# The norm ahead of the spectral block, formed in two passes by tile in place of scaling, multiplying and adding

### What does this kernel compute?

```python
def _L1_conv_ref(x, g1, be1, g2, be2, w1, b1, w2, b2, fc1_w, fc1_b, fc2_w, fc2_b):
    residual = x
    h = layernorm(x, g1, be1)      # (x - m) / sqrt(v + eps) * g + b, over 192 channels
    h = afno2d(h, w1, b1, w2, b2)  # rfft2, block-diagonal complex layers, irfft2, + its input
    h = h + residual
    ...
```

### What does the change do?

The statistics part of `norm_chunk` becomes a function of its own, `norm_stats`, which all norms still use. For ln3 alone, the scaling (four instructions that subtract the mean and multiply by the root) and the two whole-chunk instructions that multiply by the gain row and add the shift row give way to two groups of four instructions. The first computes (y - mean) * gain row and does not wait for the root. The second waits for the root and computes that times root plus shift row. The waits for `h1` to be free now stand ahead of the second group.

```diff
--- before.py
+++ after.py
@@ -81,7 +81,7 @@
         eng.wait_ge(sem, count)
 
 
-def norm_chunk(dve, nc, src, stats, mv, rstd, dst, sem, n, dst_free, beside_root=lambda: None):
+def norm_stats(dve, nc, src, stats, mv, rstd, sem, n):
 
     dve.nop(nofuse=True)
     for t in range(CT):
@@ -94,6 +94,11 @@
     ins.then_inc(sem["mean"], 1)
     dve.wait_ge(sem["mean"], n + 1)
     nc.vector.tensor_scalar(rstd[:, 0, :], mv[:, :, 1], EPS, None, ALU.add).then_inc(sem["var"], 1)
+
+
+def norm_chunk(dve, nc, src, stats, mv, rstd, dst, sem, n, dst_free, beside_root=lambda: None):
+
+    norm_stats(dve, nc, src, stats, mv, rstd, sem, n)
     beside_root()
     dve.wait_ge(sem["rstd"], n + 1)
     dst_free()
@@ -1607,16 +1612,20 @@
                     lo_of_hidden(c, up0, tiles)
                 mlp_sum(c, up0, x1b_ok, lambda: wait_used(dve, r3_ok, c))
                 dve.wait_ge(up0["sum"], c + 1)
-                norm_chunk(dve, nc, y_sb, stats, mv, rstd, xh2[1], ln3, c, lambda: None)
-
-                dve.wait_ge(ln3["out"], c + 1)
+                norm_stats(dve, nc, y_sb, stats, mv, rstd, ln3, c)
+                for t in range(CT):
+                    ins = nc.vector.scalar_tensor_tensor(out=xh2[1][:, t, :], in0=y_sb[:, t, :], scalar=mv[:, t, 0:1],
+                                                         in1=rows[0:T, 1, :], op0=ALU.subtract, op1=ALU.mult)
+                ins.then_inc(h1_mul, 1)
+                dve.wait_ge(h1_mul, c + 1)
+                dve.wait_ge(ln3["rstd"], c + 1)
                 wait_used(dve, fw_ps, c)
                 wait_used(dve, r3_ok, c)
-                nc.vector.tensor_tensor(h1[:, :, :], xh2[1][:, :, :],
-                                        rows[0:T, 1:2, :].to_broadcast([T, CT, C]), ALU.mult).then_inc(h1_mul, 1)
-                dve.wait_ge(h1_mul, c + 1)
-                nc.vector.tensor_tensor(h1[:, :, :], h1[:, :, :],
-                                        rows[0:T, 2:3, :].to_broadcast([T, CT, C]), ALU.add).then_inc(h1_ok, 1)
+                for t in range(CT):
+                    ins = nc.vector.scalar_tensor_tensor(out=h1[:, t, :], in0=xh2[1][:, t, :],
+                                                         scalar=rstd[:, 1, t:t + 1], in1=rows[0:T, 2, :],
+                                                         op0=ALU.mult, op1=ALU.add)
+                ins.then_inc(h1_ok, 1)
 
             chunks(block0)
```

### Where does the old version spend its time?

The page is one execution under the profiler, slowest core; times in us unless marked ns, Lnnn a source line. Parts: engine busy times, 40 slices in busy tenths (PEclk is TensorE's granted clock), DMA queues, the critical chain, the costliest instruction groups (busy, mean ns, idle before and its releaser), DMA issues.

```text
span 1093.7 us, 35778 instructions
## 1 busy us (share of the span) xinstructions
PE 1020.2 (93%) x15498; PEld 720.9 (66%) x15498; DVE 856.6 (78%) x1744; ACT 701.1 (64%) x1003; POOL 146.5 (13%) x118
## 2 busy tenths in 40 slices
PE   5978698999999999999999999999988989998998
PEld 3555155766767676777777767777657776785665
DVE  4869687989999999999999999999626765132564
ACT  4766076777878787777777777777774543231654
POOL 4530002900000000000000000000024454000111
PEclk9975599999999999999999999999999999999999
DMA  4797889466666565656656566656400100222221
GB/s 121 201 233 205 296 161 166 75 116 106 108 102 115 93 112 94 109 98 108 98 102 105 102 106 104 104 87 98 71 23 1 46 23 24 56 65 71 79 88 55
DMA packets 87970, 112.80 MB, mean 103 GB/s; under 512 B 14333, under 2 KB 80194, under 8 KB 87621
## 3 DMA queue, kind: packets, MB, share of 16 engines
q1 hardware_dynamic: 87783, 110.49, 51.2%
q10 hardware_dynamic: 30, 0.02, 0.0%
HBM read 86.82 MB, written 23.21 MB: 101 GB/s over the span
## 4 chain that ended last, share of the span: by engine, by line
PE 74%; DVE 11%; DMA 6%; ACT 4%; issue 3%; POOL 2%; SPq 0%; DVEq 0%; ACTq 0%
PE ps L1083 38%; PE ps L1242 18%; PE ps L1078 14%; DVE mx_p L1543 2%; DVE stage_lo L1512 2%; DVE xh L101 2%; ACT hid_f L1010 2%; POOL rstd L109 2%; DVE stats L88 1%; PE ps L1096 1%; DMA qv<-m_d 1%; DMA m_d<-mneg 1%; PE ps L1189 1%; ACT hid L1004 1%; DMA xin<-in_x 1%
## 5 line engine op out<-in xcount | busy, mean ns | idle before, releaser
L1543 DVE TENSOR_REDUCE mx_p<-ps 128x1 f32<-128x464 f32 (+1 forms) x1080 | 608.5, 629 | 40.3 <-PE ps L1083 30.4
L960 ACT ACTIVATE prob<-ps 128x768 f32<-128x768 f32 x648 | 495.9, 810 | 190.8 <-PE ps L1083 190.1
L1083 PE MATMUL ps<-kc,qc 112*32 112x464 f16 (+1 forms) x4320 | 462.8, 370 | 7.8 <-issue 3.4
L1083 PE MATMUL ps<-qv,ka 113*32 113x384 f16 x5184 | 405.1, 327 | 15.5 <-DMA qv<-m_d 10.4
L1242 PE MATMUL ps<-prob,v_ext 128*32 128x384 f32 x2592 | 293.7, 486 | 4.2 <-issue 3.4
L1083 PEld LDWEIGHTS ps<-qv,ka 113*32 113x32 f16 x5184 | 215.3, 97 | 91.5 <-issue 33.1
L1083 PEld LDWEIGHTS ps<-kc,qc 112*32 112x32 f16 x4320 | 174.7, 95 | 106.0 <-DVE mx_p L1543 26.9
L1242 PEld LDWEIGHTS ps<-prob,v_ext 128*32 128x32 f32 x2592 | 117.4, 110 | 19.0 <-issue 5.5
L1078 PE MATMUL ps<-xnt_all,w_up 96*128 96x384 f16 x432 | 75.0, 326 | 2.8 <-ACT hid_f L1010 2.8
L1078 PE MATMUL ps<-w_dn,hid 128*96 128x192 f16 (+1 forms) x756 | 68.2, 249 | 6.7 <-DVE hid L1598 4.4
L1078 PEld LDWEIGHTS ps<-w_dn,hid 128*96 128x96 f16 (+1 forms) x756 | 63.7, 114 | 12.0 <-issue 6.1
(11 more groups left out here) (109 smaller groups left out, 839.1 us busy)
## 6 DMA issues: line engine op xcount, KB each, us to landing
qv<-rel_d SPq DMA_DIRECT2D x216, 144.0 KB
qv<-kq_d SPq DMA_DIRECT2D x108, 216.0 KB
qc<-rel_d SPq DMA_DIRECT2D x22, 216.0 KB, 4.2
xin<-in_x SPq DMA_DIRECT2D x12, 288.0 KB, 3.7
kq_d<-khl SPq DMA_DIRECT2D x24, 144.0 KB, 2.8
q_h<-kq_d SPq DMA_DIRECT2D x9, 288.0 KB, 4.8
q_w<-qw_d SPq DMA_DIRECT2D x9, 288.0 KB, 6.9
rel_d<-stage_hi SPq DMA_DIRECT2D x4, 648.0 KB, 10.7
```

Source lines behind the costliest of these rows:

```text
L960: nc.scalar.activation(prob[:, s4(p, s), :].rearrange("p (a b) -> p a b", a=2), ps[:, 3 + 2 * (s % 2):5 + 2 * (s % 2), 0:CW], ACT.Exp).the ...
L1083: ins = nc.tensor.matmul(ps[c:c + 32, bank, 0:w], l[:, c:c + 32], r, start=True, stop=True, tile_position=(0, c))
L1543: nc.vector.tensor_reduce(mx_p[:, q * GT + k // MP, k % MP:k % MP + 1], ps[:, slot, 0:min(MW, N - k % MP * MW)], AX, ALU.max).then_inc(uni ...
```

### How long did it take before?

| | |
|---|---|
| median of 3 | 1100.19 us (1096.81 to 1101.25) |
| profiled execution: its time, its span | 1095.46 us, 1093.7 us |
| granted TensorE clock, mean | 0.966 of full speed |
| PE busy | 1020.2 us (93%) |
| VectorE (DVE) busy | 856.6 us (78%) |
| ScalarE (ACT) busy | 701.1 us (64%) |
| GpSimd (POOL) busy | 146.5 us (13%) |
| chain that ended last | PE 74%, DVE 11%, DMA 6%, ACT 4% |
| in it: L101 (scaling), L109 (root), L88 (statistics) | 2%, 2%, 1% of the span |

### Faster or slower?

The kernel needs nearly the same time, 0.42% less.

| | before | after |
|---|---|---|
| median | 1097.22 us (22 runs) | 1091.86 us (22 runs) |
| ratio after / before, 95% interval | | 0.9958 (0.994 to 0.9976) |
| profiled execution: its time, its span | 1095.46, 1093.7 us | 1090.48, 1088.7 us |
| granted TensorE clock, mean | 0.966 | 0.962 |
| chain that ended last: PE, DVE, POOL | 74%, 11%, 2% | 77%, 10%, 1% |

The kernel is 0.42% faster, 4.6 us of 1097.2 (interval 2.6 to 6.6); the two medians are 5.4 us apart. VectorE's busy time has hardly moved (856.6 and 856.1 us).

What follows compares the result with a forecast made beforehand. Latency in the chunk loop through VectorE, GpSimd's root, TensorE and ScalarE was taken as the bound, no engine being full. 5 x 1.1 = 5.5 us plus 0.5 gave 6.0 us: 1100.2 to 1094.3 us, range 1089.5 to 1099.5.

Steps and rivals of the forecast that it cites:

- The cap by TensorE: In the six-chunk loop, some 3 to 4 us of VectorE work go, but TensorE holds the next start: 1.1 us remain.
- The size per round: In each chunk with a successor, the next chunk's residual sum on VectorE starts 1.1 us sooner.
- The number of rounds: In the six-chunk stage the gain applies to the five chunks that have a successor: 5 x 1.1 = 5.5 us.
- The first of the four: First chunk, counted like the others at 1.1 us; a group of four passes to cost 0.95 to 2.66 us.
- The last chunk: In the last chunk, TensorE's 0.81 us wait for a subtraction competing with these passes shrinks: 0.5 us gained.
- The end behind the fillers: In the last chunk the second group ends about 2 us sooner, but 34 filler matmuls (5.70 us) hide it.
- The clock: A shifted rhythm lowers TensorE's clock in all six chunks, 1.2 us each; with contention about 1107 us (slower: chance 0.07).

### Why was the prediction right, and which of its terms were wrong?

In what follows a round is the time from one chunk's projection sum to the next, undisturbed where the clock is full and the loop repeats itself, and the stage goes from the first projection sum in the loop to the filler matmuls.

The main cause of the measured 4.6 us (ratio 0.9958): in the loop over chunks, VectorE used to reach the next chunk's projection sum about 1.1 us after TensorE had its product ready, because its three norm passes waited for GpSimd's root and were then stretched beside GpSimd's subtractions. The change frees VectorE before TensorE is done, so TensorE sets that start. The pair with GpSimd's subtractions cut from 384 to 8 columns shows it: VectorE is then ahead of TensorE with the norm of before already (by 0.78 us, with the change by 2.38), and both norms give the same stage, 95.88 us, where in the full kernels they give 105.70 and 102.22.

- **The cap by TensorE: right.** The prediction said that VectorE is done 3 to 4 us of work sooner per chunk, but that only about 1.1 us reach the end, since the next step then waits for TensorE. After the change VectorE idles 1.17 us ahead of the projection sum in an undisturbed round, and with one of the two groups left out as well the undisturbed round stayed at 18.07 us.
- **The size per round: too small.** The undisturbed round fell from 19.48 to 18.07 us, 1.41 and not 1.1. From the MLP sum to the projection sum it went from 9.13 to 7.99, the 1.1 forecast. The other 0.27 lies behind it (10.35 to 10.08, projection sum to next MLP sum), a path that the prediction put at nothing: GpSimd's root for the other norm, which runs beside VectorE's subtractions of the hidden layer, took 1.34 instead of 1.72 us and ended 4.40 instead of 4.67 us behind the start of the projection sum. Why it is shorter in the new rhythm was not tried.
- **The number of rounds: wrong.** The prediction counted the five chunks that have a successor. The norm of a chunk stands ahead of the projection sum of the chunk two further on, so there are four. With the change in the first four chunks alone the undisturbed rounds had the full gain; with it in the last two alone they stayed at 19.48 us.
- **The first of the four gained 0.32 us, not 1.1.** Here GpSimd had three subtractions in a row (2.65 us), and one group of VectorE took 4.46 us, above the 2.66 that the prediction took as its worst case (its best case, 1.2 for a group, was low too: 1.40 undisturbed). Before the change the same subtractions had held the scalings (3.03 us). With GpSimd cut short this round took 16.75 us with either norm where the full kernel with the change takes 18.21.
- **The last chunk: wrong in sign.** The prediction counted 0.5 us of gain from less competition ahead of a wait of TensorE (0.81 us); that wait grew to 1.86 us, and the piece from its up-projection to its MLP sum grew by 1.05 us, from 13.96 to 15.01. The two groups took 2.39 and 3.28 us beside four subtractions in a row, and the two subtractions of VectorE behind them 2.63 instead of 2.05, beside GpSimd's addition for the residual, which the norm's end releases. The loss does not need the new form: with the change in the first four chunks alone and the norm of before in the last two, the stretch between the last two MLP sums was even longer (16.86 us against 15.05 before and 15.63 with the change). Counted between these sums the change loses 0.58 us. The other 0.47 of the 1.05 is that TensorE, late in the lowered clock before, began the up-projection 1.09 us behind the MLP sum instead of 0.62.
- **The end behind the fillers: right.** The last norm finished earlier (2.7 us after the variance was ready, 4.3 before), and the series of 34 filler matmuls still took 5.70 us and held the transform.
- **The clock: present, but no verdict by itself.** A stretch of lowered granted clock cost 1.64 us behind the fifth projection sum before, and 1.92 us in the second round after. So it lay elsewhere in the two profiled executions and left a difference of 0.3 us; what moved it is not shown.

By pieces at full clock the stage gained 0.32 (the first round) + 3 x 1.41 (the other three) + 0.27 (behind the fifth projection sum) - 1.05 (the last chunk) = 3.8 us, against 6.0 predicted and 4.6 (2.6 to 6.6) measured. The mechanism carried the forecast; the count of rounds, the first round and the last chunk were taken too high, the undisturbed round too low. That the sum came near is in part luck, as these errors offset each other, and the 0.8 us between 3.8 and 4.6 lies within the interval and is not located. The prediction had given the highest of its chances, 0.50, to a gain of over 0.5%; at 0.42% that did not come. The forecast time of 1094.3 us started from 1100.2, the median of three; from the median of 22 runs, 1097.2, the same sum gives 1091.2, and 1091.86 was measured.

What the two halves of the change are worth: with both groups held back until the root was there, the undisturbed round was 18.98 us. So the third pass gave 0.50 us, the overlap with the root 0.91 us. How these would split the total was not resolved: that kernel measured the same ratio, 0.9957 (0.9937 to 0.9978).

The Trainium skill, page "SBUF — State Buffer", section "Who interferes with whom", says that a VectorE instruction with two SBUF inputs contends with a GpSimd instruction that reads SBUF, and one with a single SBUF input outside the two-port modes does not. The trace agrees: the projection sum at 835.22 us of the kernel before, which takes one input from PSUM, ran for 0.95 us like all the others although a subtraction of GpSimd began at 835.48, while a group with two SBUF inputs took from 1.40 us alone to 4.46 us beside three such subtractions.

### What carries over to other kernels?

Before counting what a shorter VectorE path gives, find the other producer that its next step waits for: at that step the gain is at most the distance between the two, here 1.1 us of some 3. Then count on which of the repeats a next step stands behind it at all, here four of six. Price a VectorE pass not by its mean but by what GpSimd is doing at that moment, and look at the first and the last round of a loop by themselves, since there the overlap differs. When such passes are stretched, quieting GpSimd at that point can be worth more than fewer passes: the cut of its subtractions, which leaves work out and so only bounds it, was worth about 12 us where the shorter norm gave 4.6.

### What did the runs show of the hardware?

- **VectorE held across several GpSimd instructions.** In the first round after the change, one instruction of 96x192 elements, begun at 828.81 beside GpSimd's root (828.32 to 829.44), lasted 3.47 us where its fellows take 0.41. The next one started at 832.21, just after GpSimd's three back-to-back subtractions had ended (832.07). The view of that line:

```profile
L1617 DVE SCALAR_TENSOR_TENSOR xh<-y_sb,mv,rows x4: 406/409/3473, 828.2 to 832.2; 96x192 f32<-96x192 f32 x4
```

The Trainium skill, "SBUF — State Buffer", section "SBUF: two separate sides", calls the shared pair of ports an exclusive lock that is held for a whole instruction while the other engine blocks. The trace shows VectorE held for longer than one instruction: GpSimd's took 0.88 us each (2.65 for three).

- **Splitting by tile costs.** Four passes over 96x192 of the new form took 1.40 us undisturbed, one multiplication over 96x768 0.95 us: 0.15 us for each further instruction. Two groups of four (2.8 us) are little shorter than the four scalings and two whole passes of before (1.25 + 0.95 + 0.95 = 3.15 us). The Trainium skill, "VectorE: DVE Perf Modes", section on the TRN2 errata, speaks of a fixed extra cost per instruction with an SBUF source, so that many small tiles pay it each time, and the trace agrees in kind.
